# Two products of a decoder layer in split 16-bit halves instead of float32: the first attention's output product and the second attention's query product

## The chip, the core and the metric

The kernel runs on one core of one Trainium2 chip. The metric is the device time of one execution in microseconds (us). The engines are TensorE (PE, with its weight loads as PEld), VectorE (DVE), ScalarE (ACT), GpSimd (POOL) and SyncE (SP, which here only issues DMA). Each engine works through its own instructions in program order and waits on semaphores that others raise.

## The reference, cut to what matters

```python
def _L0_attn_ref(x, Wq, bq, Wk, bk, Wv, bv, Wo, bo, ln_g, ln_b):   # 16 heads of 16
    q, k, v = split(x @ Wq.T + bq), split(x @ Wk.T + bk), split(x @ Wv.T + bv)
    q = softmax(q, axis=-1); k = softmax(k, axis=-2)
    state = einsum('bhnd,bhne->bhde', k, v)
    out = einsum('bhnd,bhde->bhne', q, state)          # -> (b, n, 256)
    out = layernorm(out, eps=1e-5) * ln_g + ln_b
    return out @ Wo.T + bo                              # the first product of the change
def _L0_xattn_ref(queries, keys, values, ...):
    q = queries @ Wq.T + bq                             # the second product of the change
    k = keys @ Wk.T + bk; v = values @ Wv.T + bv
    return softmax(q k^T / 4) v @ Wo.T + bo             # 16 heads of 16
x = layernorm(x + attn(x))                              # x: (16, 128, 256)
x = layernorm(x + xattn(x, ctx, ctx))
x = layernorm(x + ffn(x))                               # 8 experts, the best 2 of each token
```

## The kernel before, in words

The 16 batches of 128 tokens are one tile each. Every engine runs the same kind of loop, `pipeline(head, order, emit, tail)`: a list of steps written out by hand for the first batches (head), a repeated list for i = 3 to 14 in which a word `step/lag` means step of batch i - lag, and a written-out list for the last batches (tail). So an engine has several batches in hand at once, each at another stage, and the order of the steps on each engine is fixed by hand. After the 16 batches comes the mixture of experts: POOL scatters the tokens' rows to memory by expert (32 indirect DMAs `sc:0` to `sc:31`, the first 20 for the ten batches of the first group), SP loads them back as tiles, and PE runs the experts' products on the tiles.

On PE the repeated list is `xcT/0 qk/1 ao2/5 x1T/2 x2T/6 pv/4 mT/3 st/1 qv/0 gh/6 oT/1 kk/0 q2/2 ao/1 sc/3 nat/2 kv2/1`. What matters here:

- `st` is the state, `oT` the first attention's output, once turned (features by tokens) into PSUM bank 3 and once plain into bank 4. `ao` multiplies the turned output by Wo, whose columns were scaled by the LayerNorm gain and centred before (`gw`, `mean`, `womid`). The LayerNorm of the output enters afterwards: `s0` on DVE (bn_stats, bn_aggr, veps) takes the mean and variance from bank 4, `pw0` on POOL raises the variance to the power -1/2, and `R1` on DVE adds that multiple of `ao` to the input.
- `x1T` turns the normalised row of the first block into bank 3, `q2` makes the second attention's queries from it, and `QM0` (ACT) and `QM1` (DVE) scale, mask and store them.
- `kv2` makes keys and values of the second attention, `nat` and `sc` are its scores (the maxima and the exponents), `pv` its output, `gh` the gate of the experts, for every second batch only.
- `qv` and `kk` (first attention's queries, values and keys) and `kv2` were made from 16-bit halves already: `split3` forms high by high, high by low and low by high, three products in float16 in place of one in float32.

A float32 product has two passes in a profile row (x4 is two matmuls). Banks are shared: bank 3 holds `oT`'s result, then `x1T`'s, then a quarter of `sc`'s. So `oT` of a batch has a wait for the reader of `x1T` of the batch before (semaphore `s_x1sb`), and `sc` has waits for the readers of both (`s_oT`, `s_x1sb`). `kv2` has a wait for `ex0`, the first of ACT's four exponent instructions on the scores of the `sc` just issued, since it writes into the same bank. On ACT the four steps of a batch's end are `OT qe ke QM0`, and then `ex0` to `ex3`; `ke` has to have DVE's `kmax` chain (maximum, shift, `knb`).

Of the kernel before, what the change touches and what calls it, by code (L numbers as in the profile page):

```python
# [71 lines left out]
def decoder_layer(nc, x, ctx, wpack, rows, vecs, wg1, bg1, wg2, w_in, w_out, out):  # L72
# [3 lines left out]
    with es:  # L76
# [56 lines left out]
        X1T = pair("X1T", [P, KC, P])  # L133
# [471 lines left out]
        def _(act):  # L605
# [28 lines left out]
            def emit(step, b, p, half):  # L634
# [119 lines left out]
            pipeline("XCTh:0 wh:1 XCTh:1 wh:2 qe:0 ke:0 gw:0 qkT:0 qe:1 ke:1 OT:0 K2:0 V2:0 XCTh:2 qkT:1 X1T:0 qe:2 ke:2 OT:1 QM0:0 ewh:1",  # L754
# [47 lines left out]
        def _(dve):  # L802
# [44 lines left out]
            def stats(n, p, b, src):  # L847
# [7 lines left out]
                grow = (1.0, 1.0, 4.0)[n]  # L855
# [190 lines left out]
            def emit(step, b, p, half):  # L1046
# [79 lines left out]
                if step == "QM1":  # L1126
# [148 lines left out]
        def _(pe):  # L1275
# [132 lines left out]
            def emit(step, b, p, half):  # L1408
# [94 lines left out]
                if step == "ao":  # L1503
                    if first:
                        pe.wait_ge(s_wo_mid, KC)
# [216 lines left out]
```

## Time and profile before

| | us |
|---|---|
| median of three runs | 413.77 (413.6 to 413.95) |
| the profiled execution's own time | 413.2 |
| its span, first to last instruction | 411.5 |
| busy in that span: PE / DVE / ACT / POOL | 339.7 / 308.6 / 221.7 / 218.2 |
| mean granted TensorE clock | 0.942 of 2.4 GHz |

The 16 batches take about the first 250 us of the span, the experts the rest. Busy time of PE is that of modelled, overlapping matmuls; how far apart two steps start says more than how long one row lasts. Times in the rows below are us from the start of the span.

### The profile page before, as it was taken

The page shows a single profiled execution, that of the slowest core. Times are in us where ns is not written, and L with a number is a line of the kernel's source. Part 1 is how long each engine was busy: PE and PEld are TensorE (multiplying, and loading weights), DVE is VectorE, ACT ScalarE, POOL GpSimd, SP SyncE. Part 2 cuts the span into 40 slices and gives each one's busy share as a digit, 9 for nine tenths or more (in the row PEclk, how much of TensorE's full clock was granted, in tenths as well). Part 3 has the DMA queues.
Part 4 walks back from the last instruction along what each step waited for, and adds up shares of the span by engine and source line. Part 5 has one row for each costly group of instructions (what it writes and reads, how often), then busy time and mean ns, then how long its engine had stood idle before and what let it go on. Part 6 is the DMA issues. An engine that isn't in the chain of part 4 may idle for free. (4 is left out here: it accounts for less than half of the span.)

```text
span 411.5 us, 12354 instructions
## 1 busy us (share of the span) xinstructions
PE 339.7 (83%) x4025; PEld 275.9 (67%) x4025; DVE 308.6 (75%) x912; ACT 221.7 (54%) x518; POOL 218.2 (53%) x287
## 2 busy tenths in 40 slices
PE   1977999999999999999978763798999999999100
PEld 1656777777787878777767541577899999987100
DVE  2866988888888988888878876687888655655293
ACT  3425676666667666667666654453544454443043
POOL 8335446766676666757535885735133233422183
PEclk9998999999999999999989995699999999999855
DMA  6710222202220122202101221527343222211493
GB/s 223 237 35 1 79 80 79 77 2 79 80 78 17 65 80 78 71 11 79 53 2 68 94 92 67 170 70 248 116 122 93 89 79 79 91 53 41 157 368 127
DMA packets 21388, 38.35 MB, mean 93 GB/s; under 512 B 3697, under 2 KB 11121, under 8 KB 21329
## 3 DMA queue, kind: packets, MB, share of 16 engines
q1 hardware_dynamic: 16768, 26.06, 19.7%
q0 software_dynamic: 3408, 9.41, 6.3%
q10 hardware_dynamic: 1152, 2.10, 1.4%
q8 instruction: 37, 0.61, 0.6%
q14 instruction: 23, 0.18, 0.2%
HBM read 24.71 MB, written 12.84 MB: 91 GB/s over the span
## 5 line engine op out<-in xcount | busy, mean ns | idle before, releaser
L586 POOL DMA_INDIRECT parts<-QKT,rows_all x39 | 37.6, 963 | 74.7 <-DVE QKT L1220 69.3
L328 PE MATMUL bank<-QS,EW 128*128 128x256 f16 (+1 forms) x384 | 59.5, 257 | 1.5 <-DVE XB L1033 1.5
L492 POOL TENSOR_TENSOR rstd<-veps,neghalf 128x1 f32<-128x1 f32 x48 | 38.1, 793 | 35.8 <-DVE veps L856 35.3
L1396 PE MATMUL bank<-EW,QV 128*128 x312 | 48.6, 273 | 2.1 <-DVE R L1212 1.1
L1212 DVE TENSOR_TENSOR R<-scratch,QV 128x512 f16<-128x512 f32 x39 | 26.7, 691 | 30.1 <-ACT scratch L776 19.5
L328 PE MATMUL bank<-XB,EW 128*128 128x256 f16 (+1 forms) x192 | 47.4, 256 | 0.0
L776 ACT ACTIVATE scratch<-bank 128x512 f32<-128x512 f32 x39 | 23.4, 600 | 39.6 <-PE bank L328 39.6
L328 PEld LDWEIGHTS bank<-QS,EW 128*128 x384 | 36.5, 98 | 6.5 <-issue 1.9
L1138 DVE TENSOR_REDUCE NM<-bank 128x4 bf16<-128x512 f32 x64 | 39.6, 678 | 1.5 <-PE bank L1551 1.3
L507 POOL DMA_INDIRECT bkt<-REC,dest x32 | 32.6, 1018 | 12.8 <-issue 8.4
L710 ACT ACTIVATE rows_all<-bank 128x512 f32<-128x512 f32 x64 | 33.2, 604 | 8.2 <-PE bank L1585 8.2
L1396 PEld LDWEIGHTS bank<-EW,QV 128*128 128x128 f16 x312 | 29.8, 98 | 8.7 <-issue 4.1
L328 PE MATMUL bank<-XCTh,weights 128*128 128x128 f16 x256 | 27.2, 222 | 7.6 <-ACT rows_all L710 7.6
L328 PE MATMUL bank<-weights,XCTh 128*128 128x512 f16 (+1 forms) x128 | 31.9, 338 | 2.0 <-DVE XCTl L1050 2.0
L1396 PE MATMUL bank<-EW,R 128*128 x156 | 32.7, 273 | 0.0
L328 PEld LDWEIGHTS bank<-XCTh,weights 128*128 128x128 f16 x256 | 21.0, 99 | 10.4 <-ACT rows_all L710 9.8
L625 ACT ACTIVATE QS<-bank 128x512 f16<-128x512 f32 (+1 forms) x24 | 12.5, 520 | 26.9 <-PE bank L1358 26.9
L521 POOL TENSOR_TENSOR QE<-QE,qrec 128x256 f32<-128x256 f32 x16 | 9.9, 620 | 29.6 <-DVE qrec L1094 29.6
L776 ACT ACTIVATE QV<-bank 128x512 f16<-128x512 f32 x39 | 23.5, 602 | 0.0
L328 PE MATMUL bank<-XCTl,weights 128*128 128x128 f16 x128 | 23.4, 221 | 0.0
L328 PE MATMUL bank<-weights,XCTl 128*128 128x512 f16 (+1 forms) x64 | 21.7, 338 | 0.0
L1295 PE MATMUL bank<-weights,NT 128*128 128x256 f32 x64 | 17.6, 400 | 4.2 <-DVE NT L1166 3.1
(240 smaller groups left out, 933.8 us busy)
## 6 DMA issues: line engine op xcount, KB each, us to landing
scratch<-w_in SPq DMA_DIRECT2D x8, 512.0 KB, 3.3
scratch<-w_out SPq DMA_DIRECT2D x8, 512.0 KB, 3.3
rows_all<-bkt SPq DMA_DIRECT2D x15, 262.0 KB, 3.4
XC<-x SPq DMA_DIRECT2D x16, 128.0 KB, 3.2
XC<-ctx SPq DMA_DIRECT2D x16, 128.0 KB, 3.1
EW<-parts SPq DMA_DIRECT2D x8, 256.0 KB, 6.7
EW<-parts ACTq DMA_DIRECT2D x8, 256.0 KB, 7.2
out<-rows_all SPq DMA_DIRECT2D x8, 256.0 KB, 2.1
```

Of the source, the lines that this page charges most:

```text
L328: last = pe.matmul(dst, a(c), b(c), start=(c == 0 and i == 0), stop=(c == n - 1 and i == 2))
L492: pool.tensor_tensor(rstd[n][p][:], veps[n][p][:], neghalf[:, 0:1], ALU.pow).then_inc(s_rs[n], 1)
L507: pool.indirect_dma_start(bkt, bass.IndirectOffsetOnAxis(ap=dest[:, k, b:b + 1], axis=0), REC[:, b, :], None)\
L521: pool.tensor_tensor(QE[p][:].rearrange("p (h d) -> p h d", h=NH), QE[p][:].rearrange("p (h d) -> p h d", h=NH), qrec[p][:].unsqueeze(2).t ...
L586: pool.indirect_dma_start(parts, bass.IndirectOffsetOnAxis(ap=home[:, t, f:f + 1], axis=0), Y[t % 2][:, f, :], None).then_inc(s_put[t % 2] ...
L625: act.activation(dst, src, ACT.Copy, scale=scale).then_inc(signal, 1)
L710: act.activation(EX[p][:, u, :, :], chunks(bank[SC_BANK[u]], 4), ACT.Exp, scale=DH ** -0.5)\
L776: act.activation(dst[t % 2][:, hc * g:hc * g + hc, 0:n * P], chunks(bank[2 * (t % 2) + g], hc, n * P), ACT.Gelu, scale=2.0 / WSCALE).then_ ...
L1138: dve.tensor_reduce(NM[p][:, u, 0:4], chunks(bank[NAT_BANK[u]], 4), AX.X, ALU.max, negate=True).then_inc(s_mx, 1)
L1212: dve.tensor_tensor(HL[t % 2][:, part, 0:n * P], HF[t % 2][:, part, 0:n * P], HH[t % 2][:, part, 0:n * P], ALU.subtract).then_inc(s_hl, 1)
L1295: last = pe.matmul(dst, a(c), b(c), start=(c == 0), stop=(c == KC - 1))
L1396: last = pe.matmul(bank[4 + t % 2][:, f * D:(f + 1) * D], a[t % 2][:, h, f * P:(f + 1) * P], b[:, h, :], start=(h == 0 and i == 0 and f == 0),
```

## The change

The readers of `oT` and `x1T` now leave two float16 tiles each. ACT copies the PSUM result to the high half (`OTh`, `X1Th`), as it copied it to the float32 tile before. Then DVE subtracts the high half from PSUM and stores the low half (`OTl`, `X1Tl`); only that second instruction raises `s_oT` and `s_x1sb`. `ao` and `q2` use `split3`. The weights are split once, scaled by 64: Wo by `woh` (ACT) and `wol` (DVE) into the scratch buffer, the query weights by `w2h` and `w2l` into the columns that Wo had. The factor 64 leaves again through the variance that `s0` hands on (times 64 squared) and through a second mask divided by 64.

```diff
+        OTh = pair("OTh", [P, KC, P], f16)
+        OTl = pair("OTl", [P, KC, P], f16)
...
-                    copy(OT[p][:], chunks(bank[B_O], KC), s_oT)
+                    copy(OTh[p][:], chunks(bank[B_O], KC), s_oTh)
+                if step == "woh":
+                    act.wait_ge(s_wo_mid, KC)
+                    act.wait_ge(s_wsp_l, 3 * KC)
+                    copy(woh[:], wf[:, :, FO:FO + D], s_woh, PSCALE)
...
-                    copy(X1T[p][:], chunks(bank[B_X1], KC), s_x1sb)
+                    copy(X1Th[p][:], chunks(bank[B_X1], KC), s_x1h)
+                if step == "w2h":
+                    act.wait_ge(s_wol, KC)
+                    copy(w2h, wf[:, :, FQ2:FQ2 + D], s_woh, PSCALE)
...
-                grow = (1.0, 1.0, 4.0)[n]
+                grow = (PSCALE * PSCALE, 1.0, 4.0)[n]
...
+                if step == "X1l":
+                    dve.wait_ge(s_x1h, b + 1)
+                    if past(b, 2):
+                        dve.wait_ge(s_q2_ps, b - 1)
+                    dve.tensor_tensor(X1Tl[p][:], chunks(bank[B_X1], KC), X1Th[p][:], ALU.subtract).then_inc(s_x1sb, 1)
+                if step == "w2l":
+                    dve.wait_ge(s_woh, 2)
+                    for c in range(KC):
+                        dve.scalar_tensor_tensor(w2l[:, c, :], wf[:, c, FQ2:FQ2 + D], PSCALE, w2h[:, c, :],
+                                                 ALU.mult, ALU.subtract).then_inc(s_wol, 1)
+                if step == "OTl":
+                    dve.wait_ge(s_oTh, b + 1)
+                    if past(b, 2):
+                        dve.wait_ge(s_ao_ps, b - 1)
+                    dve.tensor_tensor(OTl[p][:], chunks(bank[B_O], KC), OTh[p][:], ALU.subtract).then_inc(s_oT, 1)
...
-                    full(bank[B_AO][:, 0:D], lambda c: OT[p][:, c, :], lambda c: wf[:, c, FO:FO + D]).then_inc(s_ao_ps, 1)
+                    split3(pe, bank[B_AO][:, 0:D], lambda c: OTh[p][:, c, :], lambda c: OTl[p][:, c, :],
+                           lambda c: woh[:, c, :], lambda c: wol[:, c, :]).then_inc(s_ao_ps, 1)
...
-                        last = full(bank[(B_Q2, B_Q2B)[f]][:, 0:P], lambda c: wf[:, c, FQ2 + f * P:FQ2 + (f + 1) * P],
-                                    lambda c: X1T[p][:, c, :])
+                        last = split3(pe, bank[(B_Q2, B_Q2B)[f]][:, 0:P],
+                                      lambda c: w2h[:, c, f * P:(f + 1) * P], lambda c: w2l[:, c, f * P:(f + 1) * P],
+                                      lambda c: X1Th[p][:, c, :], lambda c: X1Tl[p][:, c, :])
...
-                     "mx0/3 mx1/3 mx2/3 mx3/3 XCTl/0 R2/5 s2/5 ewl/2 STm/1 O2T/4 qvsb/0 qmax/0 s0/1 kmax/0 "
+                     "mx0/3 mx1/3 mx2/3 mx3/3 XCTl/0 R2/5 s2/5 ewl/2 STm/1 O2T/4 X1l/2 qvsb/0 qmax/0 s0/1 OTl/1 kmax/0 "
```

In DVE's repeated list, from the product with the softmax reciprocal (`O2T`, tile NT) to `kmax`, the program before has these rows (line, operation, out<-in, shape; the digit behind a tile is its buffer):

```order
L1144 TENSOR_TENSOR NT0<-bank7,RS0 128x512
L1068 SCALAR_TENSOR_TENSOR QV0<-bank0,rowb 128x512
L1085 TENSOR_REDUCE qmax0<-QV0 128x16
L850 BN_STATS bst0_1<-bank4 128x6
L853 BN_AGGR mv0_1<-bst0_1 128x2
L856 TENSOR_SCALAR veps0_1<-mv0_1 128x1
L1074 TENSOR_REDUCE kmax0<-bank7 128x2
```

and the changed program these (its line numbers are its own):

```order
L1180 TENSOR_TENSOR NT0<-bank7,RS0 128x512
L1127 TENSOR_TENSOR X1Tl0<-bank3,X1Th0 128x256
L1084 SCALAR_TENSOR_TENSOR QV0<-bank0,rowb 128x512
L1101 TENSOR_REDUCE qmax0<-QV0 128x16
L866 BN_STATS bst0_1<-bank4 128x6
L869 BN_AGGR mv0_1<-bst0_1 128x2
L872 TENSOR_SCALAR veps0_1<-mv0_1 128x1
L1137 TENSOR_TENSOR OTl1<-bank3,OTh1 128x256
L1090 TENSOR_REDUCE kmax0<-bank7 128x2
```

One instruction came in ahead of QV and one ahead of kmax.

In DVE's written-out head, the rows from the last part of `kmax:2` to `R1:1` (krec0 is the reciprocal for batch 2, bst0_1 the statistics of batch 1) were these before:

```order
L1082 TENSOR_TENSOR knb0<-vec,kmax0 128x2
L1089 TENSOR_REDUCE qsum0<-QE0 128x16
L1094 RECIPROCAL qrec0<-qsum0 128x16
L1097 RECIPROCAL krec0<-ksum0 128x2
L850 BN_STATS bst0_1<-bank4 128x6
L853 BN_AGGR mv0_1<-bst0_1 128x2
L856 TENSOR_SCALAR veps0_1<-mv0_1 128x1
L1116 SCALAR_TENSOR_TENSOR R1<-bank6,rstd0_1,XB1 128x256
```

and are these now:

```order
L1098 TENSOR_TENSOR knb0<-vec,kmax0 128x2
L1105 TENSOR_REDUCE qsum0<-QE0 128x16
L1110 RECIPROCAL qrec0<-qsum0 128x16
L1113 RECIPROCAL krec0<-ksum0 128x2
L1127 TENSOR_TENSOR X1Tl0<-bank3,X1Th0 128x256
L866 BN_STATS bst0_1<-bank4 128x6
L869 BN_AGGR mv0_1<-bst0_1 128x2
L872 TENSOR_SCALAR veps0_1<-mv0_1 128x1
L1137 TENSOR_TENSOR OTl1<-bank3,OTh1 128x256
L1152 SCALAR_TENSOR_TENSOR R1<-bank6,rstd0_1,XB1 128x256
```

The low half of batch 0's normalised row came in behind the reciprocal for batch 2, and the low half of batch 1's output behind the statistics. Further ahead in DVE's head, `wol:0` (two instructions of 128x256) came in ahead of `STm:0`, `OTl:0` ahead of `R1:0`, and `w2l:0` (two more) ahead of `XCTl:2`; on ACT `woh:0` came in ahead of `OTh:0` and `w2h:0` ahead of `XCTh:2`. In DVE's tail `X1l:14` follows `O2T:12`, `OTl:15` follows `s0:15`, and `X1l:15` comes ahead of `O2T:13`. PE's order of steps and the wait of `oT` for `s_x1sb` are as they were; what moved is who raises `s_x1sb` and `s_oT`: DVE, behind the low half, in place of ACT.

## Rows read from the trace of the kernel before

**Rows 1.** The page, second part: TensorE's granted clock in 40 slices of the span.
```profile
PEclk9998999999999999999989995699999999999855
```

**Rows 2.** Timeline of PE, a batch without gate: start us, us, engine, line, operation, tiles.
```profile
99.70 0.23 PE L328 MATMUL bank<-XCTh,weights 128*128 128x128 f16 x1 [0.58 <-ACT rows_all L710]
...
101.04 0.60 PE L1300 MATMUL bank<-ident,XC 128*128 128x128 f32 x4
...
107.04 0.61 PE L1498 MATMUL bank<-QKT,ST 128*128 128x128 f32 x4
...
108.60 1.11 PE L1295 MATMUL bank<-X1T,weights 128*128 128x128 f32 x8
109.55 1.03 PE L1295 MATMUL bank<-weights,OT 128*128 128x256 f32 x4
110.51 0.40 PE L1581 MATMUL bank<-MT,pick 32*128 32x128 bf16 x16
...
112.64 0.23 PE L328 MATMUL bank<-XCTh,weights 128*128 128x128 f16 x1 [0.56 <-ACT rows_all L710]
```

**Rows 3.** Timeline of DVE in the same batch.
```profile
106.76 0.69 DVE L1144 TENSOR_TENSOR NT<-bank,RS 128x512 f32<-128x512 f32 x1 [0.20 <-ACT RS L719]
107.36 0.68 DVE L1068 SCALAR_TENSOR_TENSOR QV<-bank,rowb 128x512 f32<-128x512 f32 x1
...
108.42 0.42 DVE L850 BATCH_NORM_STATS2 bst<-bank 128x6 f32<-128x256 f32 x1
...
109.23 0.41 DVE L1074 TENSOR_REDUCE kmax<-bank 128x2 f32<-128x256 f32 x1
```

**Rows 4.** Timeline of ACT in the same batch.
```profile
110.07 0.37 ACT L656 ACTIVATE KE<-bank,knb 128x128 f32<-128x128 f32 x1 [0.22 <-DVE knb L1082]
...
110.77 0.80 ACT L697 ACTIVATE QM<-bank,bq2m,mask 128x128 f32<-128x128 f32 x2
111.99 1.57 ACT L710 ACTIVATE rows_all<-bank 128x512 f32<-128x512 f32 x3 [0.42 <-PE bank L1585]
```

**Rows 5.** Timelines of PE and DVE, the next batch, with gate.
```profile
120.66 0.71 PE L1498 MATMUL bank<-QKT,ST 128*128 128x128 f32 x4
...
121.86 0.43 DVE L850 BATCH_NORM_STATS2 bst<-bank 128x6 f32<-128x256 f32 x1 [0.42 <-PE bank L1500]
...
126.36 0.23 PE L328 MATMUL bank<-XCTh,weights 128*128 128x128 f16 x1 [0.58 <-ACT rows_all L710]
```

**Rows 6.** Timeline of DVE: a 128x256 sum of PSUM and memory, and the instruction behind it.
```profile
25.39 0.42 DVE L1122 TENSOR_TENSOR rowb<-bank,rowb 128x256 f32<-128x256 f32 x1
25.72 0.42 DVE L850 BATCH_NORM_STATS2 bst<-R 128x6 f32<-128x256 f32 x1
```

**Rows 7.** Timeline of PE, the written-out first batches.
```profile
23.83 1.10 PE L1295 MATMUL bank<-weights,OT 128*128 128x256 f32 x4 [0.56 <-ACT OT L625]
...
30.15 0.68 PE L1498 MATMUL bank<-QKT,ST 128*128 128x128 f32 x4 [0.52 <-issue]
...
32.49 1.88 PE L1295 MATMUL bank<-weights,OT 128*128 128x256 f32 x4 [1.21 <-ACT OT L625]
...
35.87 0.31 PE L328 MATMUL bank<-XCTh,weights 128*128 128x128 f16 x1
```

**Rows 8.** Timeline of DVE, the written-out first batches.
```profile
21.44 0.61 DVE L1104 SCALAR_TENSOR_TENSOR ST<-bank,krec,blockmask 128x128 f32<-128x128 f32 x2 [0.42 <-PE bank L1486]
...
32.20 0.17 DVE L1097 RECIPROCAL krec<-ksum 128x2 f32<-128x2 f32 x1 [0.26 <-ACT KE L656]
```

**Rows 9.** Timelines of DVE and POOL, the written-out last batches.
```profile
217.56 0.69 DVE L1144 TENSOR_TENSOR NT<-bank,RS 128x512 f32<-128x512 f32 x1 [0.29 <-ACT RS L719]
...
218.89 0.43 DVE L850 BATCH_NORM_STATS2 bst<-bank 128x6 f32<-128x256 f32 x1
...
222.99 0.55 POOL L492 TENSOR_TENSOR rstd<-veps,neghalf 128x1 f32<-128x1 f32 x1 [2.49 <-DVE veps L856]
...
252.42 1.16 POOL L507 DMA_INDIRECT bkt<-REC,dest  x1 [0.20 <-issue]
```

More of the change, by code:

```diff
@@ L103, in decoder_layer @@
         scratch = sb("scratch", [P, 4096])
+        w2h, w2l = (wf[:, :, FO:FO + D].bitcast(f16)[:, :, D * k:D * k + D] for k in range(2))
+        woh, wol = (scratch[:, EARLY // 2 * P + 256 * k:EARLY // 2 * P + 256 * k + 256].bitcast(f16)
+                    .rearrange("p (k n) -> p k n", k=KC) for k in range(2))
         stage = scratch[:, 0:KC * NHL].rearrange("p (k n) -> p k n", k=KC)
@@ L132, in decoder_layer @@
         X1 = pair("X1", [P, D])
-        X1T = pair("X1T", [P, KC, P])
+        X1Th = pair("X1Th", [P, KC, P], f16)
+        X1Tl = pair("X1Tl", [P, KC, P], f16)
         K2 = pair("K2", [P, KC, P])
@@ L262, in decoder_layer @@
         s_o_ps, s_oT, s_ao_ps = sem("s_o_ps"), sem("s_oT"), sem("s_ao_ps")
+        s_oTh, s_woh, s_wol = sem("s_oTh"), sem("s_woh"), sem("s_wol")
+        s_x1h = sem("s_x1h")
         s_bs = [sem(f"s_bs{n}") for n in range(3)]
@@ L753, in emit @@
                     act.activation(EW_v[:, e, 0, q, :], EWF[q], ACT.Copy, scale=WSCALE).then_inc(s_ewh, 1)
-            pipeline("XCTh:0 wh:1 XCTh:1 wh:2 qe:0 ke:0 gw:0 qkT:0 qe:1 ke:1 OT:0 K2:0 V2:0 XCTh:2 qkT:1 X1T:0 qe:2 ke:2 OT:1 QM0:0 ewh:1",
+            pipeline("XCTh:0 wh:1 XCTh:1 wh:2 qe:0 ke:0 gw:0 qkT:0 qe:1 ke:1 woh:0 OT:0 K2:0 V2:0 w2h:0 XCTh:2 qkT:1 X1T:0 qe:2 ke:2 OT:1 QM0:0 ewh:1",
                      "ex0/4 ex1/4 ex2/4 ex3/4 XCTh/0 qkT/1 X2T/6 K2/2 X1T/2 MTc/3 V2/2 lns/4 rec/4 ewh/1 "
@@ L1106, in emit @@
                            .then_inc(s_st, 1)
+                if step == "X1l":
[13 more added lines that the diff above has]
+                    dve.tensor_tensor(OTl[p][:], chunks(bank[B_O], KC), OTh[p][:], ALU.subtract).then_inc(s_oT, 1)
+                if step == "wol":
+                    dve.wait_ge(s_woh, 1)
+                    for c in range(KC):
+                        dve.scalar_tensor_tensor(wol[:, c, :], wf[:, c, FO:FO + D], PSCALE, woh[:, c, :],
+                                                 ALU.mult, ALU.subtract).then_inc(s_wol, 1)
                 if step == "s0":
@@ L1130, in emit @@
                     for q in range(2):
-                        dve.tensor_scalar(QM[p][:, 1, q, :], bank[B_Q2B][:, 0:P], mask2[:, q:q + 1],
+                        dve.tensor_scalar(QM[p][:, 1, q, :], bank[B_Q2B][:, 0:P], mask_s[:, q:q + 1],
                                           bq2m[:, q, 1:2], ALU.mult, ALU.add).then_inc(s_qm1, 1)
@@ L1190, in emit @@
                     whose(b)
-            pipeline("XCTl:0 wl:1 consts:0 qvsb:0 qmax:0 kmax:0 bofold:0 XCTl:1 wl:2 qsum:0 krec:0 qvsb:1 qmax:1 kmax:1 womid:0 masks:0 STm:0 qsum:1 krec:1 s0:0 R1:0 s1:0 XCTl:2 STm:1 qvsb:2 qmax:2 kmax:2 qsum:2 krec:2 s0:1 R1:1 s1:1 QM1:0",
-                     "mx0/3 mx1/3 mx2/3 mx3/3 XCTl/0 R2/5 s2/5 ewl/2 STm/1 O2T/4 qvsb/0 qmax/0 s0/1 kmax/0 "
+            pipeline("XCTl:0 wl:1 consts:0 qvsb:0 qmax:0 kmax:0 bofold:0 XCTl:1 wl:2 qsum:0 krec:0 qvsb:1 qmax:1 kmax:1 womid:0 masks:0 wol:0 STm:0 qsum:1 krec:1 s0:0 OTl:0 R1:0 s1:0 w2l:0 XCTl:2 STm:1 qvsb:2 qmax:2 kmax:2 qsum:2 krec:2 X1l:0 s0:1 OTl:1 R1:1 s1:1 QM1:0",
+                     "mx0/3 mx1/3 mx2/3 mx3/3 XCTl/0 R2/5 s2/5 ewl/2 STm/1 O2T/4 X1l/2 qvsb/0 qmax/0 s0/1 OTl/1 kmax/0 "
                           "QM1/2 R1/1 qsum/0 s1/1 krec/0", emit,
[1 row of a table removed]
[1 row of a table added]
                      "qsum:15 s1:14 krec:15 "
[1 row of a table removed]
[1 row of a table added]
                      "QM1:14 R1:15 s1:15 "
[1 row of a table removed]
[1 row of a table added]
                      "mx3:15 R2:13 s2:13 ewl:15 O2T:14 nr:14 n2:13 ewl:16 R2:14 s2:14 O2T:15 nr:15 full:1 R2:15 s2:15 n2:14 "
@@ L1521, in emit @@
                 if step == "q2":
+                    if first:
+                        pe.wait_ge(s_wol, 2 * KC)
                     pe.wait_ge(s_x1sb, b + 1)
```

7 lines of the change are left out of this document (4 added, 3 removed), and 6 rows, old and new, of the table negate.

## Prediction

> **What bounds the kernel now.** I read the timeline of PE over one batch of the repeated list first, because PE is the engine that the change relieves, and took a batch without the experts' gate [rows 2]. The batch runs from one `kv2` (99.70) to the next (112.64), 12.94 us, and all but the 0.56 us in front of `kv2` is filled; that wait is for `ex0` on ACT, which itself needs the `sc` issued just before. In the next batch, with a gate, the distance is 13.72 us (112.64 to 126.36) [rows 2, 5]. So PE's order sets the pace, and a step that gets shorter between `kv2` and `sc` would shorten the batch, if nothing else were late.
>
> Then I read DVE over the same stretch, since it gets the new work [rows 3]. From NT (106.76), where it waits only 0.20 us for ACT, its instructions follow each other without a gap: QV at 107.36, the statistics bst at 108.42, kmax at 109.23. It waits at NT because ACT's reciprocal, which comes behind PE's `pv`, is last there; whatever DVE is late by ahead of NT is taken up by that wait and a larger one ahead of it, and whatever comes behind NT is not. Last I read ACT behind kmax [rows 4]: KE starts 0.84 after kmax, QM 0.70 after KE, lasts 0.80, and `ex0` at 111.99 had waited only 0.42 for PE. So a second chain lies close beside PE's: NT, QV, qmax, bst, kmax (DVE), KE, QM, ex0 (ACT), `kv2`. It has 0.42 us to spare in this batch, and it is the one that the change lengthens.
>
> **What PE gains.** `q2` and `ao` took 1.91 us (108.60 to 110.51) [rows 2]. Their new forms are twelve products of 128 columns and six of 256, which are exactly the products of `kv2`: 1.34 us (99.70 to 101.04), half of it for each. That is 0.57 us less a batch.
>
> **What DVE gets, and what waits for it.** Two subtractions of 128x256 from PSUM a batch. The nearest row took 0.42 to its result, and the next instruction started 0.33 behind it [rows 6]. I take 0.33 for what they push back and 0.42 for what waits for their result; both ends together (0.33 or 0.42 everywhere) are worth some 0.1 us a subtraction.
>
> The Trainium skill (VectorE: DVE Perf Modes, the walkthrough of mode 1x) calls one result per cycle the fallback for float32 and PSUM operands, and gives the engine 0.96 GHz: an estimate of 0.27 us for 256 elements, so a 16-bit output alone buys nothing. By that figure for both distances the batch below would be about 0.2 us shorter and the total some 2 us less; the row has the fixed part in it, and I go by the row.
>
> Now the walk through a batch, in us behind its `kv2`. Before: NT at 7.06, QV at 7.66, bst at 8.72, kmax at 9.53, KE at 10.37, QM at 11.07, ex0 at 12.29 [rows 2 to 4]. The changed DVE puts `X1l` where QV began, 7.66, result at 8.08. `oT` has a wait for `s_x1sb`, since it writes into the bank that `x1T` wrote, and `s_x1sb` now comes from `X1l`. So `oT` starts at 8.13 and not at 7.34 (107.04) [rows 2]; PE stands still for 0.8 us. In the gated batch `oT` came at 8.02 anyhow (120.66), and its statistics started 1.20 later (121.86) [rows 5]. With that 1.20, bst is at 9.33, `OTl` 0.81 later at 10.14 (in kmax's old place), its result at 10.56, kmax at 10.47, KE 11.31, QM 12.01, and ACT is free for ex0 at about 12.71. PE gets to `ao` at 10.61 instead of about 9.6, to `sc` 0.67 later at 11.28, and `sc` to ex0 takes 1.48 (110.51 to 111.99), which gives 12.76. Both chains end together; with 0.65 from ex0 to `kv2` the batch is 13.40 us. That holds for both sorts, as `X1l` and not the gate decides `oT`. A batch without gate gets 0.46 longer, one with gate 0.32 shorter. From the third `kv2` to the fourteenth there are eleven, of which four have the gate (i = 7, 9, 11, 13): 7 x 0.46 - 4 x 0.32 = **+1.9 us**. The 0.57 that PE saves is gone in the wait.
>
> **The head.** Four delays in line. `wol:0` stands ahead of ST0 (21.44) [rows 8] and itself waits for ACT's `woh`, which waits for `womid`: an estimate of 0.56 us from two DVE instructions of 0.42 [rows 6] behind an ACT copy of 512 columns (0.52 apart [rows 4]), less what ST0 waited anyhow, 0.42 [rows 8]; bounds 0.2 and 1.0. `ao:0` (23.83) had 0.5 us of ACT copy before it [rows 7]; it now has bst to kmax's place 0.81, `OTl` 0.42 and two hand-overs, 1.33: 0.8 later, and it ends 0.3 sooner. `w2l:0` puts 0.8 ahead of `XCTl:2`, for which `qv:2` waits. That is 0.56 + 0.8 - 0.3 + 0.8 = 1.9 us on everything up to krec of batch 2, at 32.20 before [rows 8]. Then the costly place: `X1l:0` stands behind krec, so its result comes at 32.20 + 1.9 + 0.1 + 0.42 = 34.6, and `oT:1`, which began at 30.15 with nothing of DVE's late list to wait for [rows 7], begins at 34.65. Then 1.20 to the statistics, 0.81, 0.42 and 0.05: `ao:1` at 37.1 instead of 32.49, 4.6 later. Before, `ao:1` and `q2:0` took 3.38 us (32.49 to 35.87), as the clock stood at its lower level there (1.88 for a product that takes 1.03 elsewhere) [rows 1, 2, 7]; at full clock they take 1.34 now. `kv2:1` then starts at 38.45 against 35.87, **+2.6 us**, and the third batch hands that on, since it is DVE's list that runs through there.
>
> **The tail.** In the last gated batch QM is 0.44 later (12.01 against 121.86 + 0.81 + 0.84 + 0.70 - 112.64 = 11.57 [rows 2 to 5]), and behind QM:13 stand the gate's activation and `ex0:12` on ACT: **+0.4**. For batch 15, NT (217.56) [rows 9] is followed by `X1l:14`, whose result comes at 218.58; `oT:15` waits for it, bst follows 1.20 later at 219.83 instead of 218.89, and `OTl:15` adds 0.33 ahead of `R1:15`. So the power of batch 15 on POOL (222.99 before) comes **1.3 us** later, and behind it in POOL's order stand the scatters, a row without a long gap up to the one at 252.42 [rows 9], for which the experts' first tiles wait. Nothing of the change is behind that; the delay goes through to the end.
>
> Sum: 1.9 + 2.6 + 0.4 + 1.3 = 6.2 us. Against the profiled execution's own 413.2 us that is 419.4; the median of the runs shown lies 0.57 above it, so I forecast **419.8 us**, slower.
>
> **The rivals.** (1) PE stays the bound and DVE's two instructions vanish in its waits. Then 11 batches and the tail's two give 13 x 0.57 = 7.4 us back, and with the head's 2.6 the time is about 409. It speaks for it that PE is filled and DVE has waits; against it that those waits lie ahead of NT and the new work behind it. It decides at one place: `X1l`'s result would have to be there 7.3 us behind `kv2`, and the rows give 8.08. (2) The wait of `oT` is smaller than I think (a shorter `X1l`, or NT sooner), and only the serial list of DVE counts: then bst is at 9.05 in a batch without gate, the batch 13.15 (+0.2), the gated one about 13.3 (-0.4), together about 0, and head and tail alone leave +3 to +4: 417. (3) The clock. The granted clock is 0.8 in two single slices, the fourth (31 to 41 us) and the twenty-first (206 to 216), so it stood at its lower level, 1.2 GHz, for a part of each [rows 1], behind PE's longest waits; and the change makes the head sparser: between 31 and 37 PE has hardly more than `oT:1`. At the lower level the new `ao:1`, `q2:0` and `kv2:1` take up to 1.3 to 2 us more, 421 to 422; were both low stretches of before gone, it would be 418. The Trainium skill (TensorE: Matmul & The Clock Gate, the closing table) says that idle gaps between bursts of products bring the half rate back; the page's PEclk row agrees that there are such stretches, and by the rule the dearer case is the likelier of the two. (4) The float16 products are not faster at all on PE. This changes little, since PE waits anyhow: 420 to 421.
>
> **How the numbers follow.** My forecast 0.65; rival 3's dearer case 0.12; rival 2 0.10; rival 4 0.02; rival 1 0.07; and 0.04 that gains and losses cancel. Within 0.2% (0.8 us, about what a measurement of this kernel can tell from no change) thus 0.04, rounded up to 0.05; faster 0.07; slower 0.88. Own range of the forecast: the prices of the subtractions move it by 1.5 either way, the head's estimate by 0.5, the clock by 1.7: 417 to 422.5. With rival 2 below and rival 3 above I give 415.8 to 423.3.
>
> **What would show it.** In a batch without gate, PE idle 0.8 us in front of `oT`, released by `X1Tl`, and again in front of `ao`, released by `OTl`; `kv2` to `kv2` near 13.4 us in both sorts; 12 products of `q2` in 0.67 us; `kv2:1` at about 38.5 and the fourteenth `kv2` near 197; the first scatter 6 us later, and the last part of the span as long as before. Wrong would be the forecast if `oT` has no wait of its own, if the gate-free batch is below 13.0, or if the head's `oT:1` starts before 33.

## The result, and the profile of the changed kernel

The change makes the kernel slower: 424.75 us (median of 8 runs, 423.95 to 426.61) against 413.69 (413.13 to 414.12), ratio 1.0274, 95% interval 1.0257 to 1.0290. That is 11.1 us; forecast were 6.2. The profiled execution took 428.21 us, its span 426.3 against 411.5, so it is one of the long ones, and the places below sum to its 14.8 us.

| stretch of the span | before | after | longer by | forecast |
|---|---|---|---|---|
| start to `qv:1` on PE | 15.37 | 16.01 | 0.6 | 0 |
| from there to the third `kv2` | 33.09 | 39.00 | 5.9 | 2.6 |
| third to fourteenth `kv2` | 144.17 | 147.95 | 3.8 | 1.9 |
| fourteenth `kv2` to first scatter | 31.26 | 34.02 | 2.8 | 1.7 |
| first scatter to first tile's turn on PE | 35.06 | 36.55 | 1.5 | 0 |
| from there to the end | 152.6 | 152.8 | 0.2 | 0 |

The first row is the same instructions in both kernels. Over all profiled executions of this case `qv:1` began between 15.37 and 16.55, in the three with the products and weights of the kernel before at 15.37 to 15.68; why it varies isn't shown, and it is counted apart. So is the fifth: PE there waits for the first tile's load (1.24 us before, 2.57 after), and in other kernels of this case that wait was 1.14 to 2.95 without an order that goes with the change.

First a batch without gate, on PE, then DVE, then ACT. The columns are those of [rows 2 to 4], which show the same places before.

```profile
108.11 0.23 PE L336 MATMUL bank<-XCTh,weights 128*128 128x128 f16 x1 [0.17 <-ACT rows_all L725]
...
116.29 0.68 PE L1534 MATMUL bank<-QKT,ST 128*128 128x128 f32 x4 [0.68 <-issue]
...
117.92 0.22 PE L336 MATMUL bank<-X1Th,weights 128*128 128x128 f16 x1
...
118.77 0.39 PE L336 MATMUL bank<-scratch,OTh 128*128 128x256 f16 x2
...
119.53 0.40 PE L1621 MATMUL bank<-MT,pick 32*128 32x128 bf16 x16
...
121.66 0.23 PE L336 MATMUL bank<-XCTh,weights 128*128 128x128 f16 x1 [0.18 <-ACT rows_all L725]
```
```profile
115.17 0.69 DVE L1180 TENSOR_TENSOR NT<-bank,RS 128x512 f32<-128x512 f32 x1 [0.20 <-ACT RS L734]
115.77 0.41 DVE L1127 TENSOR_TENSOR X1Tl<-bank,X1Th 128x256 f16<-128x256 f32 x1
...
117.46 0.43 DVE L866 BATCH_NORM_STATS2 bst<-bank 128x6 f32<-128x256 f32 x1 [0.22 <-PE bank L1536]
...
118.29 0.42 DVE L1137 TENSOR_TENSOR OTl<-bank,OTh 128x256 f16<-128x256 f32 x1
118.63 0.41 DVE L1090 TENSOR_REDUCE kmax<-bank 128x2 f32<-128x256 f32 x1
```
```profile
119.47 0.37 ACT L664 ACTIVATE KE<-bank,knb 128x128 f32<-128x128 f32 x1 [1.08 <-DVE knb L1098]
...
120.17 0.80 ACT L712 ACTIVATE QM<-bank,bq2m,mask_s 128x128 f32<-128x128 f32 x2
121.00 1.57 ACT L725 ACTIVATE rows_all<-bank 128x512 f32<-128x512 f32 x3
```

`oT` (116.29) stands still for 0.68 us in front, 8.18 behind its `kv2`, where it came at 7.34 before. It follows `X1Tl` (115.77 + 0.41), though the row names "issue" as its releaser: the engine list, not that name, tells who was last. `X1Tl` itself is where QV stood, right behind NT. Behind it all is late to the end: `ao` at 118.77, `kmax` at 118.63, and `ex0` (121.00) comes directly behind QM on ACT, with no wait of its own. The distance from `kv2` to `kv2` is 13.55 us, in batches with gate too. The twelve and six products are as fast as forecast: the twelve of `q2` start 0.056 us apart, 0.67 in all, and the six of `ao` 0.11 apart. From `ao` to `sc` there are 0.76 all the same (118.77 to 119.53), as `sc` starts 0.20 behind the last of the six.

Next the head on PE, which answers to [rows 7], and the granted clock of the page, which answers to [rows 1].

```profile
PEclk9995999999999999999979998589999999999855
```
```profile
35.12 1.19 PE L1534 MATMUL bank<-QKT,ST 128*128 128x128 f32 x4 [3.15 <-issue]
36.11 1.06 PE L1536 MATMUL bank<-ST,QKT 128*128 128x128 f32 x4
38.50 0.61 PE L336 MATMUL bank<-scratch,OTh 128*128 128x256 f16 x2 [1.33 <-DVE OTl L1137]
...
43.73 0.61 PE L1591 MATMUL bank<-K,QM 32*128 32x128 bf16 x16
```

`oT:1` starts where the forecast has it (34.65 plus the start's 0.6). But its four products take 1.19 us, 0.68 elsewhere, and from `ao:1` (38.50) to `nat:0` (43.73) there are 5.23 us where 2.7 were expected. The clock's line has a 5 in the fourth slice instead of an 8, and from 36 to 44 us the granted clock was 0.50: PE ran through this stretch at 1.2 GHz.

Last the tail, NT of batch 15 on DVE, then the power and the first scatter on POOL; [rows 9] has the same NT and power before, and the last of the twenty scatters.

```profile
229.28 0.69 DVE L1180 TENSOR_TENSOR NT<-bank,RS 128x512 f32<-128x512 f32 x1 [0.29 <-ACT RS L734]
...
236.08 0.55 POOL L500 TENSOR_TENSOR rstd<-veps,neghalf 128x1 f32<-128x1 f32 x1 [2.84 <-DVE veps L872]
236.98 1.28 POOL L515 DMA_INDIRECT bkt<-REC,dest  x1 [0.35 <-issue]
```

### The profile page after: what moved, and what is told of

Its sections match the earlier page's. It is cut to its first block and busy times, and to the rows that moved or that the text cites. A ratio compares the mean times of both kernels' runs of the same rounds, so it can differ in the third digit from the quotient of the medians.

```text
span 426.3 us, 12616 instructions
## 1 busy us (share of the span) xinstructions
PE 342.7 (80%) x4121; PEld 272.1 (64%) x4121; DVE 320.0 (75%) x949; ACT 222.9 (52%) x520; POOL 219.0 (51%) x287
## 5 line engine op out<-in xcount | busy, mean ns | idle before, releaser
L336 PE MATMUL bank<-XCTh,weights 128*128 128x128 f16 x256 | 28.7, 229 | 2.9 <-ACT rows_all L725 2.9
L336 PEld LDWEIGHTS bank<-XCTh,weights 128*128 128x128 f16 x256 | 21.9, 103 | 5.8 <-ACT rows_all L725 5.1
L336 PE MATMUL bank<-XCTl,weights 128*128 128x128 f16 x128 | 24.7, 228 | 0.0
L1534 PE MATMUL bank<-QKT,ST 128*128 128x128 f32 x64 | 11.5, 304 | 12.0 <-issue 10.3
```

The source lines that it names most:

```text
L336: last = pe.matmul(dst, a(c), b(c), start=(c == 0 and i == 0), stop=(c == n - 1 and i == 2))
L1534: pe.matmul(bank[B_O][:, c * P:(c + 1) * P], ST[p][:, c, :], QKT[p][:, c, :], start=True, stop=True)
```

## The experiments

Theory: the subtraction `X1l` stands in DVE's list where PE has to wait for it, and this wait, not the work, costs the time. First rival: DVE's list is the bound, and each subtraction costs its time wherever it stands. Second rival: the clock of TensorE makes the part that the forecast missed. "Batch" is the distance between two `kv2`, without and with gate; before it is 12.94 and 13.72, after 13.55 and 13.55.

| kernel | us (before beside it) | ratio, 95% interval | batch without, with gate | third `kv2` |
|---|---|---|---|---|
| e1 `X1l` early | 418.44 (413.46) | 1.0115 (1.0067 to 1.0163) | 12.90, 13.42 | 52.19 |
| e2 output product only | 414.52 (413.46) | 1.0039 (1.0012 to 1.0065) | 12.91, 13.51 | 50.62 |
| e3 query product only | 424.20 (413.46) | 1.0260 (1.0229 to 1.0290) | 13.63, 13.63 | 52.14 |
| e4 no low halves | 408.90 (413.46) | 0.9893 (0.9868 to 0.9918) | 12.45, 13.24 | 49.22 |
| e5 `X1l` early in the head | 423.88 (413.89) | 1.0259 (1.0232 to 1.0286) | 13.55, 13.55 | 51.79 |
| e5b `X1l` early in list and tail | 420.27 (413.89) | 1.0167 (1.0124 to 1.0210) | 12.91, 13.42 | 52.49 |
| e6 wait only | 429.40 (414.07) | 1.0377 (1.0347 to 1.0407) | 13.85, 13.85 | 54.71 |
| e7 more moved | 424.12 (413.89) | 1.0261 (1.0238 to 1.0284) | 13.27, 14.07 | 50.26 |
| e8 query product, `X1l` early | 412.59 (414.07) | 0.9964 (0.9948 to 0.9980) | 12.72, 13.50 | 49.71 |
| e9 change with filled gaps | 423.73 (413.89) | 1.0264 (1.0214 to 1.0313) | 13.55, 13.55 | 51.48 |
| e10 e1, cheap expert weights | 415.46 (414.07) | 1.0030 (1.0011 to 1.0050) | 12.91, 13.42 | 52.15 |
| e11 e1, weights' splits late | 418.41 (414.07) | 1.0109 (1.0075 to 1.0142) | 12.91, 13.42 | 52.31 |
| e12 e8 with filled gaps | 411.01 (414.09) | 0.9926 (0.9899 to 0.9954) | 12.72, 13.50 | 48.17 |
| e13 the change again | 426.89 (414.09) | 1.0298 (1.0263 to 1.0333) | 13.55, 13.55 | 55.32 |
| e14 e9 again, beside e13 | 423.81 (414.09) | 1.0238 (1.0202 to 1.0274) | 13.55, 13.55 | 51.83 |
| e15 before with filled gaps | 414.33 (413.97) | 0.9993 (0.9969 to 1.0016) | 12.94, 13.72 | 47.55 |

**Is PE the bound, and is the split product faster? (e4)** ACT releases PE, DVE has no subtraction, and the output lacks the low halves of the activations:
```diff
-                    copy(OTh[p][:], chunks(bank[B_O], KC), s_oTh)
+                    copy(OTh[p][:], chunks(bank[B_O], KC), s_oT)
...
-                    copy(X1Th[p][:], chunks(bank[B_X1], KC), s_x1h)
+                    copy(X1Th[p][:], chunks(bank[B_X1], KC), s_x1sb)
```


> Both products split with all 18 products and the split weights, but the two low halves of the activations are tiles of zeros that are set once, so DVE has no OTl and no X1l and PE waits for ACT alone, as before the change (the output lacks the low halves of the activations). Theory (PE was the bound and the products are faster): batch 12.4 without gate, 13.2 with one, head 1 to 2 us later, 406 to 410. Rival (the split products are no gain for PE, or another chain bound the batch): 412 or more.

It took 408.90 us, 4.6 less than before. The batches are 12.45 and 13.24, 0.49 and 0.48 shorter. So the products give most of the 0.57 that they promised, and the time of the change lies in the subtractions or in the waits for them, which e4 leaves out together.

**Which of the two, and its place? (e1, e2, e3)** e1 moves only words of DVE's order:
```diff
-  ewl/2 STm/1 O2T/4 X1l/2 qvsb/0 ...
+  ewl/2 X1l/2 STm/1 O2T/4 qvsb/0 ...
```


> The changed kernel with X1l moved forward in DVE's order: in the list in front of STm/1 instead of behind O2T/4, in the head in front of kmax:2 instead of behind krec:2, in the tail in front of STm:14 and STm:15; X1l:15 stays. Theory (the loss is the wait of oT for X1l's place): oT goes back to about 7.4 us behind kv2 in a batch without gate, the batch becomes about 13.15 without and 13.3 with a gate instead of 13.55, the head's oT:1 comes near 33 instead of 35.1, and the time is 417 to 420. Rival (DVE's list is 0.8 us longer wherever the subtraction stands): batch near 13.5, 423 to 425. Rival of the head (the lower clock makes the loss there, and it stays as long as PE has a gap): kv2:2 stays at 55 whatever the batch does.

> Only the output product ao is split (woh, wol, OTl kept); q2 stays in float32 with X1T as before, so oT has no wait for DVE. Theory: oT back at 7.3 us, ao waits for OTl, PE saves 0.28 us a batch: batch 12.75 to 12.9 without gate, 13.5 with one, the head some 1 to 2 us later; 412 to 415. Rival (any subtraction from PSUM on DVE costs its time, wherever): batch 13.25, 417 to 419.

> Only the queries' product q2 is split (w2h, w2l, X1l kept, in the places of the change); ao stays in float32 and has no OTl. Theory: the wait of oT for X1l stays, so oT is at 8.1 us behind kv2 and the batch at 13.4 to 13.5 in both sorts, the head's oT:1 near 34: 418 to 422, nearly the whole loss of the change. Rival (each subtraction costs alike): halfway between the two kernels, 418 or less, with the batch at 13.2.

e3 alone is as slow as the whole change (2 us slower than expected, its batch 13.63; why that is above the change's 13.55 isn't shown), e2 alone costs 1.1 us, and e1, with every instruction of the change, gets more than half of the loss back (batches 12.90 and 13.42, where the theory had 13.15 and 13.3). The first rival, which wanted a batch of 13.5 from e1, is out. Here are DVE and PE of e1 in a batch without gate that began at 129.57:

```profile
135.60 0.42 DVE L1127 TENSOR_TENSOR X1Tl<-bank,X1Th 128x256 f16<-128x256 f32 x1
...
136.62 0.69 DVE L1180 TENSOR_TENSOR NT<-bank,RS 128x512 f32<-128x512 f32 x1
...
139.10 0.42 DVE L1137 TENSOR_TENSOR OTl<-bank,OTh 128x256 f16<-128x256 f32 x1
139.44 0.41 DVE L1090 TENSOR_REDUCE kmax<-bank 128x2 f32<-128x256 f32 x1
```
```profile
136.91 0.61 PE L1534 MATMUL bank<-QKT,ST 128*128 128x128 f32 x4
...
139.58 0.39 PE L336 MATMUL bank<-scratch,OTh 128*128 128x256 f16 x2 [0.28 <-DVE OTl L1137]
```

`oT` is back at 7.34 behind `kv2`, without a wait; NT starts at 7.05 as ever, so the moved subtraction was taken up by DVE's waits ahead of it. What stays is `OTl`: `ao` waits 0.28 for it, and `kmax`, behind it, sends `ex0` off 0.33 later.

The Trainium skill (PSUM — Partial Sum Buffer, PSUM bank collisions raise a hardware error) says that TensorE writing and another engine reading one bank, in the same partitions, at once is an error and not a stall, so the wait of `oT` on the bank that `X1l` reads can't be dropped; no run here drops it. That placing is enough e1 shows: it keeps the wait, and `oT` has no idle time in front of it there.

**The wait without the products (e6).**
```diff
+                if step == "X1l":
+                    dve.wait_ge(s_x1h, b + 1)
+                    dve.tensor_tensor(X1Tl[p][:], chunks(bank[B_X1], KC), X1T[p][:], ALU.subtract).then_inc(s_x1sb, 1)
```


> The kernel before, with its float32 products and unsplit weights, and only the two subtractions of DVE in the places of the change, into tiles that nothing reads; PE waits for them as in the change. Theory (the wait does the harm, and the split products hide part of it): oT 8.1 to 8.2 us behind kv2, batch 13.8 to 13.9 in both sorts, 425 to 428, slower than the change itself. Rival (the split products or the weights cost something of their own): batch 13.55 or less, 421 to 423.

The batch is 13.85, as expected, and the time 429.40, 1.4 above the range that the theory gave. The rival, that the split products or weights cost something of their own, wanted a batch of 13.55 or less and is out.

**Head and list apart (e5, e5b).** The same move at one place each.

> Only the head's X1l:0 is moved, in front of kmax:2; loop and tail as in the change. Theory (the head's loss is X1l's place and, by the gap that it makes, the lower clock): oT:1 near 33.2 instead of 35.1, ao:1 to kv2:1 at full clock, kv2:2 near 52.2 instead of 55.0, batches stay at 13.55, 421 to 423. Rival (the head's delay is absorbed later, the loop decides alone): 424 to 425.

> Only X1l of the repeated list and of the tail is moved, X1l:0 stays behind krec:2. Theory: head as in the change (kv2:2 near 55), batches 12.9 and 13.4 as with all moved, so 5.0 us less over the loop, and 1 to 2 less in the tail: 418 to 420. Rival (the loop follows the head, DVE's list is the bound): 423 or more.

The list's part comes out as expected (batches as in e1; 420.27, 0.3 above the range). The head's does not: e5 gains 3.2 us up to the third `kv2`, yet its ratio is 1.0259, hardly below the change's 1.0274, and above its range. And e5b, whose head has the very order of the change, reached the third `kv2` at 52.49 and not at 55. Its PE in the head:

```profile
34.82 0.68 PE L1534 MATMUL bank<-QKT,ST 128*128 128x128 f32 x4 [3.15 <-issue]
...
37.28 0.61 PE L336 MATMUL bank<-scratch,OTh 128*128 128x256 f16 x2 [1.33 <-DVE OTl L1137]
...
41.43 0.41 PE L1591 MATMUL bank<-K,QM 32*128 32x128 bf16 x16
```
The gap of 3.15 us is there, `oT:1` starts as in the change, but runs at 2.4 GHz (0.68, not 1.19), and `nat:0` comes at 41.43 instead of 43.73. The lower level came later and was shorter: `ao:1` ran at it (0.61 for two products, 0.39 elsewhere), the granted clock was 0.50 from 38 to 40 us, and 0.95 from 40 to 42. With order and waits equal, the clock is what differs.

That also shrinks what `X1l:0` costs in the head. In e5 `oT:1` came at 32.69, but `ao:1`, behind 2.49 us of wait for `OTl:1`, at 36.31, and a part of what follows was at the lower level too (0.63 from 38 to 41). From `qv:1` to `nat:0`, the last step of PE's head, there are 24.98 us in e5, 25.74 in e5b and 27.72 in the change, at a mean granted clock (31 to 46 us) of 0.89, 0.89 and 0.66. So the place of `X1l:0` is worth 0.8 us in the head, and the clock 2.0.

**The clock (e9, e13, e14, e15, e12).** Products that nothing reads fill PE's gaps in the head:
```diff
+                if step == "fill":
+                    for n in range((13, 4)[b]):
+                        pe.matmul(bank[B_Q2][:, 0:512], XCTh[0][:, 0, :], wh[:, 0, 0:512], start=True, stop=True)
...
-  x1T:0 oT:1 ao:1 q2:0 kv2:1 nat:0
+  x1T:0 fill:0 oT:1 fill:1 ao:1 q2:0 kv2:1 nat:0
```


> The changed kernel with products on PE that nothing reads: 13 of 128x512 in front of the head's oT:1 and 4 in front of ao:1, where PE stands still for 3.15 and 1.33 us. No wait is changed. Theory (the miss in the head is the clock, which falls behind those gaps): oT:1 still at about 35.1, but its products, ao:1, q2:0 and kv2:1 at the higher level, so kv2:1 ends some 3 us earlier and the time is 421 to 422.5. Rival (the head's loss is the waits themselves): 424 to 425, or more if the added products come in the way.

> The changed kernel once more, as the partner of the next run on the same chip: 424.5 to 425.5. Theory (the head's miss is the clock): its profile again shows the lower level through ao:1, q2:0 and kv2:1. Rival (that was a chance of one execution): the head at the higher level, kv2:1 near 38.5 and kv2:2 near 51.5.

> The changed kernel with the 17 unread products in PE's two gaps of the head, once more and with more rounds, since four times fell into two groups 3.4 us apart. Theory (the clock in the head is worth some 3 us wherever the products hold it): the head at the higher level in the profile, median 421 to 423.5, shorter than the changed kernel beside it by 1.5 to 3.5. Rival (what is won in the head is lost again at a later place where the clock falls): no difference between the two.

e9 took 423.73 us (before beside it 413.89; ratio 1.0264, 1.0214 to 1.0313), hardly less than the change and above the expected 421 to 422.5; its four runs lay at 421.9, 422.1, 425.3 and 426.1. So it was run again beside the change: 423.81 (e14) against 426.89 (e13), both above what was expected of them, by 0.3 and 1.4. The busy table by windows (PE, PEld, DVE, ACT, POOL with counts, then the granted clock) first for e13, then for e14:

```profile
35.00:38.00 3.00, 2.05 (x8) 1.78 (x8) 0.75 (x2) 0.38 (x1) 0.00 (x0) 0.50 0.00 0
38.00:41.00 3.00, 2.20 (x15) 1.83 (x16) 1.33 (x5) 0.00 (x0) 1.16 (x2) 0.50 0.00 0
41.00:44.00 3.00, 3.00 (x24) 2.37 (x21) 1.22 (x5) 1.75 (x3) 2.02 (x3) 0.50 0.00 0
```
```profile
35.00:38.00 3.00, 2.36 (x16) 1.62 (x17) 1.17 (x5) 0.38 (x1) 0.68 (x2) 1.00 0.00 0
38.00:41.00 3.00, 2.69 (x51) 2.36 (x48) 1.89 (x6) 1.75 (x3) 1.31 (x3) 1.00 0.00 0
41.00:44.00 3.00, 1.61 (x23) 1.05 (x11) 2.71 (x5) 1.74 (x5) 2.33 (x3) 1.00 0.02 5
```

Half clock for nine microseconds in the one, full clock in the other. And e14's rows:
```profile
31.85 2.97 PE L1541 MATMUL bank<-weights,XCTh 128*128 128x512 f16 x13
...
35.17 0.68 PE L1534 MATMUL bank<-QKT,ST 128*128 128x128 f32 x4 [0.35 <-issue]
...
38.97 0.22 PE L336 MATMUL bank<-XCTh,weights 128*128 128x128 f16 x1
```
`oT:1` isn't earlier than in the change (35.12); `kv2:1` is at 38.97, where the forecast at full clock had 38.45 (39.1 with the late start). The third `kv2` is 3.5 us ahead of e13's, and the medians are 3.1 apart. The executions overlap, though: e14's six lay at 422.1 to 423.1 and 424.5 to 425.7, e13's at 424.6 to 428.8.

The kernel before was given the same filling, with 2 and 5 products:

> The kernel before, all products in float32, with 7 products on PE that nothing reads in the head: 2 in front of oT:1 and 5 in front of ao:1. Theory (the low stretch of the head costs the kernel before too, for ao:1 and q2:0 took 3.4 us where 1.9 do at the higher level): 411.8 to 412.8, so that half or more of what the version with one split product and filled gaps gains is the clock's, and the split product's own part is about 1.5 us. Rival (the kernel before loses nothing by its low stretch): 413.5 to 414.5.

It reached the fourteenth `kv2` 0.9 us earlier (191.72 against 192.63), yet its median did not move (0.9993, 0.9969 to 1.0016): the rival held. The granted clock of its page says where the gain of this execution went:
```profile
PEclk9999999999999999999969995699999999999655
```
The head's 8 has become a 9, and the 8 of the 21st slice [rows 1] a 6. From the row behind `nat:13` to the first scatter PE's granted clock was 0.81 on the mean, and that took 17.96 us; before it was 0.90 and 16.83. What made that stretch longer isn't shown: it stood at 0.90 in e9, e12 and e14, whose heads were filled too, and at 0.81 in e5b, whose head was not. Three of the twelve runs, those with the highest mean clock (0.948 and 0.949), took 411.1 to 411.6.

**Can the two products be had with less? (e7, e10, e11)**

> All products and subtractions of the change, in another order: X1l early as before, OTl and kmax in front of the statistics s0 instead of behind them, qsum in front of R1, and in the head wol and w2l where DVE waits, OTl:1 in front of qsum:2, OT:1 in front of ke:2 on ACT. Theory (only the two waits of PE and the place of kmax cost anything): ao no longer waits for OTl, batches 12.45 to 12.7 without and 13.25 with a gate, kv2:2 near 50, 408 to 412, faster than before the change. Rival (DVE's 0.7 us more of work a batch stay on the chain through kmax, KE, QM and ex0): batch 12.9, 415 to 417.

> The kernel with X1l early everywhere, and DVE's step for the experts' low weights (1.13 us a batch) made a plain copy of 16-bit halves (the experts' low weights are then wrong). Theory (with X1l early DVE's full list is the bound, 12.9 us of work in 12.9): batches fall to PE's 12.45 to 12.55 without and 13.25 with a gate, 414 to 415.5. Rival (what is left is PE's wait of ao for OTl): the batch stays above 12.8, 417 or more.

> The kernel with X1l early everywhere, and in the head wol behind krec:1 and w2l behind STm:1, where DVE waits, instead of ahead of STm:0 and XCTl:2. Theory (each of the two weights' splits costs its 0.5 to 0.8 us in the head): kv2:2 at 51 instead of 52.2, 416.5 to 417.5. Rival (they hide already): kv2:2 at 52.2, 418.4.

All three missed the theory's batches or head; that e10's 415.46 lies in its range is luck, since its batches did not move. In e7 `ao` has no wait any more, but two others take its place; PE and then DVE in the batch from 130.77:
```profile
140.67 0.38 PE L336 MATMUL bank<-scratch,OTh 128*128 128x256 f16 x2
...
141.21 0.41 PE L1621 MATMUL bank<-MT,pick 32*128 32x128 bf16 x16
...
143.70 0.41 PE L1591 MATMUL bank<-K,QM 32*128 32x128 bf16 x16 [1.16 <-issue]
```
```profile
140.68 0.43 DVE L866 BATCH_NORM_STATS2 bst<-bank 128x6 f32<-128x256 f32 x1
...
142.79 0.48 DVE L1152 SCALAR_TENSOR_TENSOR R<-bank,rstd,XB 128x256 f32<-128x256 f32 x1
```
`sc` writes the bank that the statistics read, `nat` the bank that `R1` reads; with both moved back, `nat` stands still for 1.16 us behind `R1` (142.79 + 0.48). The edit was too large to be free, and its 424.12 refutes what was expected of it, not the place of `X1l`.

e10, which stores high halves where the experts' low weights belong, took nearly 0.8 us a batch from DVE, and the batch moved by no more than 0.01. So e1's 12.90 is not the sum of DVE's list. What is left is the chain from NT over `OTl`, `kmax`, KE and QM to `ex0`, where nothing was taken away. Its median is 3 us below e1's all the same, on another chip; the two profiles show no place for that (fourteenth `kv2` 195.09 and 195.13, first scatter 226.81 and 226.72), and it stays open. e11 freed ST0 (`oT:0` at 22.95 behind 0.77 us of wait, at 23.43 behind 1.25 in e1), and `ao:1` came 0.8 us earlier too, as the theory had it; here it is in e11, then in e1:
```profile
36.00 0.61 PE L336 MATMUL bank<-scratch,OTh 128*128 128x256 f16 x2 [2.50 <-DVE OTl L1137]
```
```profile
36.79 0.39 PE L336 MATMUL bank<-scratch,OTh 128*128 128x256 f16 x2 [2.50 <-DVE OTl L1137]
```
But the same two products took 0.61 us and 0.39: e11's profile stood at 0.56 and 0.58 from 34 to 42 us, `nat:0` came at 41.23 against 40.98, and the third `kv2` at 52.31 against 52.19. So its rival, that the weights' splits hide already, is not shown either; the clock covers the difference.

**A version that beats both (e8, e12).** One split product, `X1l` early; e12 also fills PE's gaps in the head with 9 products.

> Only the queries' product q2 is split, X1l stands early (in front of STm/1, in the head in front of kmax:2) and w2l behind STm:1, where DVE waits; ao stays in float32 and has no subtraction. Theory (a subtraction costs nothing as long as DVE has a wait that takes it up and PE doesn't wait for it): PE's 0.28 us come back in full, batches 12.6 to 12.7 without and 13.3 to 13.45 with a gate, head some 1 us later, 410.5 to 412.5, faster than the kernel before. Rival (DVE's list is the bound already with one subtraction more): batch 12.9, 414 to 415.

> The kernel with the queries' product alone split, X1l early and w2l in a wait, with 9 products on PE that nothing reads in the head: 4 in front of oT:1 and 5 in front of ao:1. Theory (the lower clock through ao:1 to kv2:1 costs here too): those at the higher level, kv2:2 some 1.5 us earlier than 49.7, and 410.5 to 411.5. Rival (the head is not on the path by so much, or the clock falls later instead): 412.3 to 413.

e8 takes 0.36% less than the kernel before (412.59, 0.1 above its range), e12 0.74% less (411.01 against 414.09). Two `kv2` of e8 in a row, 12.72 apart, against 12.94 [rows 2]:
```profile
126.27 0.23 PE L334 MATMUL bank<-XCTh,weights 128*128 128x128 f16 x1 [0.58 <-ACT rows_all L723]
...
138.99 0.23 PE L334 MATMUL bank<-XCTh,weights 128*128 128x128 f16 x1 [0.33 <-ACT rows_all L723]
```
PE's 0.28 us come back nearly in full (0.22). How much of e12's further gain is lasting is open: e8 and e12 ran on different chips, and in e15 a like filling left the median of the kernel before where it was.

## Why the prediction was wrong in size and right about the waits

The direction and the waits came out, the size did not. Two steps failed: "ACT is free for ex0 at about 12.71" in the loop, and "at full clock they take 1.34 now" in the head.

**What bounds, and where `oT` waits: right.** In the batch shown, NT is 7.06, `X1l` 7.66, its result 8.07, `oT` 8.18 behind `kv2`; forecast were 7.06, 7.66, 8.08, 8.13. Statistics 9.35 (9.33), `OTl` 10.18 (10.14), `kmax` 10.52 (10.47), KE 11.36 (11.31), QM 12.06 (12.01), `ao` 10.66 (10.61). A batch with gate became as long as one without, as forecast. Rival 1 (PE stays the bound) and rival 2 are out by these rows; e4 shows what rival 1 would have been, 408.9 against the 409 worked out for it, by luck in its terms: the eleven batches gained 5.3 us, not 6.3, and the third `kv2` came 0.8 late, not 2.6. Rival 4 is out by the products' own rows.

**The loop's term: mis-sized, 1.9 forecast, 3.8 measured.** The failed step is "ACT is free for ex0 at about 12.71". QM's own row says 0.80 [rows 4]; the step counted 0.70, and the next copy starts 0.83 behind QM (120.17, 121.00). With the 0.05 us by which everything behind `oT` is late, `ex0` is at 12.89 and the batch 13.55 instead of 13.40. PE's side was also short: `sc` came 0.76 behind `ao` and not 0.67; the 0.09 stand between the last product of `ao` and `sc`, and what they are isn't shown. They decide nothing, since `ex0` comes directly behind QM. Seven batches lost 0.61 to 0.80 (sum 4.5) and four gated ones gained 0.17 (0.7).

**The head's term: near in its waits, wrong in its clock.** "At full clock they take 1.34 now" is the step that failed. One term of the waits does not follow from its own figures: two instructions of 0.42 behind 0.52, less 0.42, make 0.94 and not 0.56; measured were 0.49 (ST0 at 22.57 against 21.44, less the start's 0.64). With the clock held (e14) the third `kv2` is 3.4 us late, 0.7 of it by the start: 2.7 for the 2.6 forecast. In the profile of the change the stretch was at 1.2 GHz and took 3.2 us more (e13 against e14: 3.5, of which 0.3 by the start). That is rival 3's dearer case, which I gave 0.12 and priced at 1.3 to 2 us: it counted `ao:1`, `q2:0` and `kv2:1` and left out `oT:1`, which also ran at the lower level (1.19 for 0.68). The Trainium skill (TensorE: Matmul & The Clock Gate, Why this matters for your kernels) names idle gaps between bursts as what brings the half rate; e13 and e14 agree, the 3.15 us in front of `oT:1` and the 1.33 in front of `ao:1` being what the 17 products fill. That the kernel before had a low stretch in its head too, with no gap above 1.21 us there [rows 7], and that e5b ran `oT:1` behind the same gap at full clock, says that a gap alone does not decide it.

**The tail's term: right in its order, moved by the clock.** From NT of batch 15 to the power on POOL there were 5.43 us before (217.56 to 222.99) [rows 9] and 6.80 after (229.28 to 236.08): 1.37, forecast 1.3. In all, the fourteenth `kv2` to the first scatter took 2.8 us more, where 1.7 were forecast. From the row behind `nat:13` to the first scatter the change took 19.42 us at a mean granted clock of 0.82, and with the same order of the tail e5 took 18.28 at 0.91 and e14 17.32 at 0.90, where the kernel before had 16.83 at 0.90. From the fourteenth `kv2` to the first scatter, e5 was 1.6 us longer than the kernel before and e14 0.7. So the forecast lies within what the order alone gave, and some 1 to 2 us come and go with the clock.

**The sum.** What the forecast is short of in the profile is 0.6 (start), 3.2 (clock in the head), 1.9 (loop), 1.1 (tail) and 1.5 (first tile's load), 8.3 in all, and 0.3 for rounding and the last row. The median lies 3.5 us below the profiled execution, so of the two clock terms and the load only a part is in it; how the median's 11.1 us divide among them isn't shown, since only profiled executions have rows. That the clock in the head is not all of the miss e14 shows: with it held the change still loses 9.7 us (423.81 against 414.09), and its profile is 9.5 longer than that of the kernel before: 0.7 start, 2.7 head, 3.8 loop, 0.7 tail, and 1.7 behind the first scatter, where nothing was forecast. Only the loop's 1.9 are in every profile with the change's list. The forecast's last step is off as well, by 0.2: 419.4 and 0.57 make 420.0.

## What to carry to other kernels

An instruction that is added to an engine with waits was free here ahead of a wait that took it up; behind it, it delayed its own engine and every engine that waited for its result, 0.65 us a batch (12.90 to 13.55, e1 to the change) for an instruction of 0.41. Over the eleven batches of the list the same two subtractions cost 3.8 us with `X1l` in one place, and let 1.2 us be gained with it in another (144.17, 147.95, 142.94). Walk the chain on the second engine as exactly as the one on the bound, duration by duration, because when two chains end 0.05 us apart an error of 0.10 in one row is multiplied by the number of batches. Where a change makes TensorE's start sparser, price that stretch at the lower clock as well, for all products in it, and widen the range by it.

## What the runs showed of the hardware that was not expected

- Holding the clock in the head gained 0.9 us there and nothing in the median of the kernel before (e15). In its profile the tail's low stretch was longer (mean granted 0.81 for 0.90, 17.96 us for 16.83). That the one brings the other isn't shown, and e9, e12 and e14, with filled heads and 0.90 in the tail, speak against it.
- The same order of instructions with the same 3.15 us gap ran its next products at 1.2 GHz in one profile (1.19 us for four) and at 2.4 GHz in another (0.68), where the lower level began only with `ao:1`.
- The spread of runs was larger, too: 423.95 to 426.61 for the change, 422.09 to 425.74 for e14, against 413.13 to 414.12 for the kernel before. The three longest executions of the change (428.21, 426.99, 426.61) had a mean granted clock of 0.932, 0.926 and 0.935, the three shortest (423.95, 424.56, 424.57) 0.940, 0.940 and 0.939. That the clock makes the spread is likely, not shown.
